# Attention inside a macaron kernel: the matmuls for the row maxima spread evenly and shifted by a unit, the ones-matmuls put behind the weighted sums

### Which function is being tuned?

```
x = x + 0.5 * ffn0(layernorm(x));  x = x + mix0(layernorm(x));  x = x + 0.5 * ffn0(layernorm(x))
x = x + 0.5 * ffn1(layernorm(x))
x = x + attention(layernorm(x))          # the change is here
x = x + 0.5 * ffn1(layernorm(x))
# x is (2, 1024, 128) float32
# attention, seen as (4, 256, 128) for the shapes of its weights but run on (2, 1024, 128):
q = (x @ Wq.T).reshape(b, t, 8, 32); kv = x @ Wkv_down.T
k = (kv @ Wk_up.T).reshape(b, t, 8, 32); v = (kv @ Wv_up.T).reshape(b, t, 8, 32)
attn = softmax(einsum('bqhd,bkhd->bhqk', q, k) * 32 ** -0.5)
out = einsum('bhqk,bkhd->bqhd', attn, v).reshape(b, t, 256) @ Wo.T
```

### What was edited?

The 32 halves of a phase are run four in each unit (before: 5, 5, 5, 5, 5, 4, 3 and none), and their stream begins one unit earlier, so that the last unit of a phase already runs the first four halves of the phase after next. Phase 1 takes them in seven units. The item "rows" keeps its place, first in the last unit of a phase. VectorE forms the maxima after the halves of the seventh unit, as before. The ones-matmuls of a pair move from the middle of the pair's next odd unit to behind the weighted sums of the even unit ahead of it. Nothing is added or left out in the computation.

```diff
-        HALF_RATE = (5, 5, 5, 5, 5, 4, 3, 0)
+        HALF_RATE = HALVES // KT
+        FIRST_HALVES = (5, 5, 5, 5, 4, 4, 4)
         def items_of(at):
+            items = []
             p, r = divmod(at, KT)
-            items = []
-            if p + 1 < PHASES:
-                first = sum(HALF_RATE[:r])
-                items += [("half", p + 1, first + k) for k in range(HALF_RATE[r])]
-                if r == KT - 1:
-                    items.append(("rows", p + 1, 0))
+            if r == KT - 1 and p + 1 < PHASES:
+                items.append(("rows", p + 1, 0))
+            p, r = divmod(at + 1, KT)
+            if p == 0:
+                first = sum(FIRST_HALVES[:at])
+                items += [("half", 1, first + k) for k in range(FIRST_HALVES[at])]
+            elif p + 1 < PHASES:
+                items += [("half", p + 1, HALF_RATE * r + k) for k in range(HALF_RATE)]
...
                         for item in items[slice(*ITEM_SLOTS[j])]:
                             beside_scores(item)
-                        if j == 1 and at % 2 and at > 1:
-                            prob_sums(at // 2 - 1)
                     if at:
                         weighted_sums(at - 1)
+                    if at % 2 == 0 and at:
+                        prob_sums(at // 2 - 1)
                     beside_last(at, STEPS_LAST)
...
-                    halves = [i for kind, a, i in items if kind == "half"]
-                    for i in halves[0:3]:
-                        max_half(q + 1, i)
+                    halves = [(a, i) for kind, a, i in items if kind == "half"]
+                    for a, i in halves[0:3]:
+                        max_half(a, i)
                     if q and left >= INVERT_FROM:
                         invert(q - 1, left - INVERT_FROM, PARTS)
-                    for i in halves[3:]:
-                        max_half(q + 1, i)
-                    if halves and HALF_RATE[left + 1] == 0:
+                    for a, i in halves[3:]:
+                        max_half(a, i)
+                    if left == KT - 2 and q + 1 < PHASES:
                         max_out(q + 1)
```

### What did one profiled run look like?

The page is one execution under the profiler, slowest core; times in us unless marked ns, Lnnn a source line. Parts: engine busy times, 40 slices in busy tenths (PEclk is TensorE's granted clock), DMA queues, the critical chain, the costliest instruction groups (busy, mean ns, idle before and its releaser), DMA issues.

```text
span 827.2 us, 11386 instructions
## 1 busy us (share of the span) xinstructions
PE 735.0 (89%) x3447; PEld 462.3 (56%) x3447; DVE 568.7 (69%) x1523; ACT 518.2 (63%) x908; POOL 522.3 (63%) x457
## 2 busy tenths in 40 slices
PE   3899999744699999999987699999999999999897
PEld 2677777533477777766655354444434434337665
DVE  5556466889873563766676876877678688575763
ACT  2887887521487888866665056565665455666665
POOL 4688898611397886876675044664766466657666
PEclk9899999975799999999998589999999999999999
DMA  9100011000000000000003640043024002000000
GB/s 233 47 0 1 0 66 62 1 0 0 1 1 1 0 1 0 1 2 0 1 0 69 140 99 2 0 91 64 2 52 102 2 11 119 2 2 1 13 13 26
DMA packets 20090, 25.36 MB, mean 31 GB/s; under 512 B 5788, under 2 KB 14408, under 8 KB 19784
## 3 DMA queue, kind: packets, MB, share of 16 engines
q1 hardware_dynamic: 18744, 24.60, 11.8%
q10 hardware_dynamic: 1264, 0.14, 0.1%
q0 software_dynamic: 32, 0.00, 0.0%
HBM read 8.35 MB, written 3.67 MB: 15 GB/s over the span
## 4 chain that ended last, share of the span: by engine, by line
PE 63%; DVE 23%; ACT 6%; issue 3%; POOL 2%; DMA 2%; SPq 1%; ACTq 0%; DVEq 0%; POOLq 0%
PE ps L1110 8%; PE ps L1122 7%; PE ps L1073 6%; PE ps L764 6%; PE ps L765 5%; PE ps L766 5%; PE ps L859 5%; PE ps L856 5%; PE ps L857 5%; PE ps L1132 3%; DVE hb L1742 3%; DVE mc L1922 3%; PE ps L848 2%; DVE mc L1917 2%; DVE v_sb L1833 2%
## 5 line engine op out<-in xcount | busy, mean ns | idle before, releaser
L680 POOL TENSOR_TENSOR qst<-hb,qst 128x512 fp32r<-128x512 f32 x144 | 187.2, 1305 | 70.2 <-ACT qst L1283 67.5
L1451 ACT ACTIVATE hb<-ps 128x512 f32<-128x512 f32 x256 | 142.4, 599 | 90.8 <-PE ps L1110 75.7
L1742 DVE TENSOR_TENSOR hb<-hb,ps 128x512 f32<-128x512 f32 x192 | 130.2, 685 | 78.1 <-PE ps L848 40.1
L1283 ACT ACTIVATE qst<-hb 128x512 fp32r<-128x512 f32 x240 | 150.9, 629 | 52.0 <-DVE hb L1742 51.0
L1922 DVE TENSOR_REDUCE mc<-ps 128x1 f32<-128x512 f32 x224 | 139.9, 677 | 41.3 <-PE ps L1073 41.2
L680 POOL TENSOR_TENSOR kst<-hb,qst 128x512 fp32r<-128x512 f32 x96 | 124.4, 1306 | 36.0 <-ACT qst L1283 35.4
L746 POOL TENSOR_TENSOR acc<-hb 128x512 f32<-128x512 f32 x63 | 80.1, 1290 | 94.4 <-ACT hb L1451 94.4
L1274 ACT ACTIVATE hb<-ps,b1T 128x512 f32<-128x512 f32 x160 | 109.7, 686 | 23.6 <-PE ps L766 22.8
L1110 PE MATMUL ps<-qst,kst 98*128 98x512 f32 x256 | 109.7, 443 | 4.9 <-DMA qst<-mt 3.5
L1110 PEld LDWEIGHTS ps<-qst,kst 98*128 98x128 f32 x256 | 47.6, 190 | 87.2 <-ACT hb L1451 56.2
L857 PE MATMUL ps<-qst,kst 128*128 128x512 f32 x240 | 94.6, 394 | 0.0
(11 more groups left out here) (292 smaller groups left out, 1390.6 us busy)
## 6 DMA issues: line engine op xcount, KB each, us to landing
qst<-qk SPq DMA_DIRECT2D x48, 128.0 KB, 2.4
kst<-qk SPq DMA_DIRECT2D x48, 128.0 KB, 2.4
ffn_split<-qst SPq DMA_DIRECT2D x1, 1920.0 KB, 6.0
qst<-ffn_split SPq DMA_DIRECT2D x1, 1920.0 KB, 7.3
x<-in_L_attn_x_dram SPq DMA_DIRECT2D x2, 512.0 KB, 6.3
hb<-in_L_ffn_w_dram SPq DMA_DIRECT2D x1, 1024.0 KB, 8.6
out_dram<-x SPq DMA_DIRECT2D x4, 256.0 KB, 2.3
ffn_split<-kst SPq DMA_DIRECT2D x1, 640.0 KB, 9.2
```

What stands on the lines that cost most here:

```text
L680: nc.gpsimd.tensor_tensor(hidden_lo[u % SLOTS], hslot(S, u, True), hidden_hi[u % SLOTS].bitcast(F32), ALU.subtract).then_inc(hid_lo, 1)
L1283: A(hidden_hi[u % SLOTS], hslot(S, u, True), ACT.Copy).then_inc(hid_hi, 1)
L1451: A(probs_of(G * UN + n)[:, j, :], ps[:, at % SC_BANKS, :], ACT.Exp, scale=HD ** -0.5).then_inc(A1.ex, 1)
L1742: V.tensor_tensor(hslot(S, u, True), hslot(S, u, False), ps[:, G_BANKS[f.gate(u) % 2], :], ALU.mult).then_inc(S.gated, 1)
```

### How long did it take before?

| what | value |
|---|---|
| time, median of 3 runs | 829.04 us (828.86 to 830.04) |
| the profiled execution | 829.22 us, span 827.2 us |
| busy: TensorE, VectorE, ScalarE, GpSimd | 735.0, 568.7, 518.2, 522.3 us |
| chain that ended last, TensorE's share | 63% |
| first and last score matmul of attention (start) | 476.7 and 739.3 us |
| score matmul, 128x512 (L1110), busy | 256 times, 443 ns |
| matmul of a half (L1073), busy | 224 times, 421 ns |
| maximum of a half on VectorE (L1922) | 224 times, 677 ns |
| starts of alternating score and half matmuls | 621.71, 621.94, 622.17, 622.41 us |
| first scores of two units with ones-matmuls, one pair apart | 616.87 and 624.90 us |
| weighted sums of one unit, in the chain | 1.0 us for x8 |

### What was predicted before the run?

The prediction took TensorE's instruction stream to set attention's pace, with GpSimd's additions holding the pairs. About 5.5 us less in seven phases and 1 us more in the last gave 824.5 us, range 820.0 to 829.0.

### Did it help?

Slower: a run takes 0.62% more time than it did.

The changed kernel takes 834.92 us (median of 7 runs, 833.68 to 836.34) against 829.04 us before; the ratio is 1.0062 (95% interval 1.0043 to 1.0081). The profiled execution has a span of 832.4 us against 827.2 us.

| what | after |
|---|---|
| busy: TensorE, VectorE, ScalarE, GpSimd | 733.1, 568.9, 518.4, 523.0 us |
| score matmul (L1114), matmul of a half (L1077), maximum of a half (L1926) | 431, 428, 675 ns |
| first and last score matmul of attention (start) | 476.8 and 744.4 us |
| chain that ended last, TensorE's and GpSimd's share | 61% and 4% (before 63% and 2%) |

The account below looks back on a forecast made before the run.

Parts of the forecast that it names:

- some 0.5 to 0.7 us less for each of seven: Attention's phases before the last: most come to about 30.6 us against 31.1, together about 5.5 us less.
- GpSimd's chain: Last phase, without halves: GpSimd's additions hold the ones-matmuls, which now come one unit sooner; loses about 1 us.
- a pair of 7.4 us: Pairs of units in attention: GpSimd's last addition holds each to roughly 7.4 us, not the 7.2 TensorE alone would need.
- The saving from the moved ones-matmuls: Inside phases: behind the weighted sums each of 31 blocks saves some 0.2 us of switching, about 6 us as upper bound.
- The wait of "rows" for VectorE: At a phase's border: 0.79 us before, to fall by about 0.4 us with the ones-matmuls ahead of "rows".
- the first score's wait for the DMA: At a phase's border: 0.38 us before, to grow by about 0.3 us since less work is left behind "rows".
- The strongest way to the other side: GpSimd's chain runs 0.4 us longer, all 31 pairs wait, the gain is eaten: about 831 us; chance of slower 0.14.

### Why was the prediction wrong?

The forecast was 824.5 us, faster; the kernel took 834.92 us against 829.04. Attention is 64 units in eight phases; a unit has four score tiles and up to five "halves", the matmuls whose maxima VectorE finds for the next phase. The gain inside the phases was there, and three places that the sum priced too low or not at all took almost twice as much back: 10.95 us lost against 6.00 gained.

**Main cause.** The step that failed is the sum's "some 0.5 to 0.7 us less for each of seven": it treated seven phases as equal and put what is special in two of them at nothing. In two places of attention VectorE has other work that TensorE depends on: the division ahead of the output blocks (unit 39), and the next layer's statistics (units 47 and 48). Before, the last unit of each phase had no halves, and VectorE had that time for it. Now four maxima stand there, TensorE waits 3.63 us for the division (1.37 before) and 2.14 us for the maxima behind the statistics (0.92 before). With each of these waits its granted clock fell to 0.50, the 1.2 GHz level: it was 0.50 for the first 3.8 us of work behind the first wait, and 0.60 on the mean of 4.1 us behind the second; the output blocks took 5.88 us instead of 3.97. The two places cost 4.22 and 3.16 us, against a net loss of 5.15 us in attention; about 1.2 us of the two (estimate) are the matmuls of five halves that moved there. For the division this is shown. With the four halves out of its unit and GpSimd's addition held back, the wait was 0.82 us, the granted clock 1.00, the two units 39 and 40 took 11.75 us instead of 17.33, and the kernel 829.89 us. With the addition held back alone they took 16.74 us, with the halves away alone 14.42: both are needed, the halves weigh more, and either wait that was left (2.52 and 1.88 us) brought the clock down.

For the statistics it is not settled. Taking the halves out of the unit between the two statistics gave back only 1.0 of 3.2 us. In that run two of the small additions that end the statistics took 0.65 and 1.17 us beside GpSimd's additions, against 0.17 and 0.23 us in the run with the ones-matmuls moved alone, where these units lost nothing. But in the kernel before, the second of them took 1.23 us as well, and there the clock stayed at 1.00. In the run without those halves TensorE waited 1.14 us for the DMA and then 1.33 us for a maximum, and its clock fell to 0.51; which of these waits makes the rest of the loss was not tried.

**The last phase.** The prediction had GpSimd's chain hold the ones-matmuls there and gave it 1 us. The mechanism was right and the size was not: 3.57 us. TensorE's waits for GpSimd came to 1.9 us there (none before), and its waits for ScalarE's exponentials to 2.5 us (1.3 before). With the ones-matmuls of the last phase alone put back, the stretch returned to 26.00 us (before 25.98), and the kernel took 830.99 us. With the ones-matmuls moved and the halves left as they were, the same stretch lost 3.58 us, so the halves have no part in it. All four pairs of the stretch lost: they took 7.52, 6.88, 6.51 and 5.06 us before (the last is shorter, as attention ends in it) and 8.48, 7.80, 6.91 and 6.36 us after. The prediction's own figures, a pair of 7.4 us against 6.5 to 7.1, give 0.3 to 0.9 us for each of four pairs; the sum counted about 1 us in all.

**The inside of the phases.** The 0.5 to 0.7 us forecast for each of seven phases was about right, if anything low: units 2 to 38, some four and a half phases, gained 3.64 us. The sum did not add it up, though: seven times 0.5 to 0.7 is 3.5 to 4.9 us, and it counted 5.5. Its own terms give 825.1 to 826.5 us, still faster. A pair was forecast at 7.4 us, held by GpSimd; it took 7.27 us and was not held, as GpSimd had ended 0.05 us before TensorE came to the ones-matmuls. The saving from the moved ones-matmuls, forecast at up to 0.2 us a pair, was 0.11 us in a pair with ten halves and 0.23 us in one with seven, in the run where they alone were moved.

**The borders.** At the end of a phase TensorE transposes the negated maxima (the item "rows"), and a DMA carries them to the next phase's queries. The wait of "rows" for VectorE was to fall by 0.4 us and the first score's wait for the DMA to grow by 0.3. At the last border they went from 0.79 to 0.29 and from 0.38 to 1.38: the first was right, the second grew three times as much as forecast.

**The risk named.** The strongest way to the other side was GpSimd's chain delaying every pair, to about 831 us. It delays the last phase; the inner pairs still shortened. So the time came out slower by a route that the prediction did not name, VectorE's order in two special places.

**The two parts.** The moved ones-matmuls alone took 830.15 us (ratio 1.000), the halves alone 846.14 us (1.017), both 834.92. Each part fills a wait that the other one opens. In the halves' run "rows" waited 2.23 us for VectorE at four borders and the clock fell there; with the ones-matmuls ahead of "rows" the wait is 0.29 us. In the run with the ones-matmuls alone, first scores waited 0.25 to 1.14 us for the DMA at five borders; in the full change such a wait stands on a matmul at two, 0.23 and 1.15 us. This is why the full change is far better than its worse part. A kernel with all repairs at once was not run.

### What carries over to other kernels?

Before spreading work evenly, ask what else the engine does in the units that were left empty: an empty slot may be what lets another chain finish in time. Price the odd units (the output, the next layer's beginnings, the last phase) by themselves, since a sum over equal phases hides them. In these runs a wait of two or three microseconds on TensorE cost more than its own length, so look at the granted clock behind each of them. And when a change has two parts, run each alone: here each one filled a wait that the other opened.

### What did the runs show of the hardware?

VectorE's division of 128x512 with both inputs in SBUF took 0.68 to 0.69 us while GpSimd added nothing, and 0.97 to 1.81 us when it met an addition; it ended some 0.5 us after that addition did (with the halves out of its unit, the addition at 640.12 + 1.26 = 641.38 us and the division at 640.18 + 1.75 = 641.93 us). A copy of 128x16 took 1.22 us instead of 0.17 beside an addition, in the run with the halves alone. The maxima, which read PSUM, and the reciprocals, with one input, kept their 0.63 to 0.69 us beside additions. The Trainium skill, "SBUF — State Buffer", section "Who interferes with whom", says that a VectorE instruction with two SBUF inputs contends with a GpSimd instruction that reads SBUF, that a copy can contend too, and that tensor_reduce never does on this chip; the trace agrees, with 1.78 against 0.69 us for the division and 0.63 us for a maximum beside an addition.

TensorE's granted clock was 0.50, its 1.2 GHz level, for 3.8 us behind a wait of 3.63 us; it had fallen within that wait (1.00 from 640.0 to 641.1 us, 0.50 from 641.3 to 643.7 us). With the halves out of the division's unit it was 0.51 from 642.0 to 645.5 us behind a wait of 1.88 us, and with the output blocks a unit later 0.50 from 647 to 649 us, a wait of 1.44 us having ended at 645.54 us. It was 0.50 behind a wait of 1.48 us and 0.51 behind one of 1.33 us at the start of the last phase in two runs, and stayed at 1.00 behind 1.15 us (on the matmul's row) at the same place in the full change, and behind 1.37 and 0.82 us ahead of the output blocks. So the traces give no length of wait that parts the two cases.
